# A 4 by 32 layout for the products of layer 1 in a DLRM interaction tower, with GpSimd's splits from the first slot on

## The chip, the cores and the metric

The program runs on the 8 cores of one Trainium2 chip; each core takes 256 of the 2048 samples and no core talks to another. The metric is the device time of the slowest core in microseconds (us). Cores 0 to 3 lie on one die, cores 4 to 7 on the other.

## What is computed

Per sample 39 embedding rows of 16 floats are gathered (`e`), go through two layers of a compressed interaction network, are summed over the 16 components, and go with 16 dense numbers through a small perceptron. Cut to what matters:

```python
def _cin_layer(h, h0, W, b):
    z = jnp.einsum('bhd,bmd->bhmd', h, h0)
    z = z.reshape(z.shape[0], -1, z.shape[-1])
    y = jnp.einsum('oc,bcd->bod', W, z) + b[None, :, None]
    return jax.nn.relu(y)
h0 = x                                   # (B, 39, 16), gathered
y0 = _cin_layer(h0, h0, W0, b0)          # 39*39 products -> 128
next_hidden, direct0 = (y0[:, :64, :], y0[:, 64:, :])
direct1 = _cin_layer(next_hidden, h0, W1, b1)   # 64*39 products -> 128
z = jnp.sum(jnp.concatenate([direct0, direct1], axis=1), axis=-1)
h = jnp.concatenate([z, dense_ctx], axis=1)
h = jnp.maximum(h @ W_top1 + b_top1, 0.0)
h = jnp.maximum(h @ W_top2 + b_top2, 0.0)
y = h @ W_top3
```

All of it is float32.

## The kernel before

**Tiles.** A core's 256 samples are cut into nine tiles (`SIZES`: 16, seven of 32, 16 samples). A tile of 32 samples has 32 x 16 = 512 columns. Rows on the partitions are products, columns are (sample, component).

**Jobs and slots.** Layer 0 of a tile is four jobs `("q", 0..3)`: squares of pair sums, made from a small matmul (`broadcast`, line 660: `bb<-xt,sel`) and a square on ScalarE (`squares`, lines 475 and 477). Layer 1 is ten jobs `("p", 0..9)` of two chunks of 128 product rows each: VectorE multiplies the broadcast features `xb` by the hidden half `y2` of layer 0 (`product`, line 572: `z<-xb,y`, 128 x 1024). Twenty chunks of 128 rows hold the 64 x 39 products: 64 partitions for one feature and 64 for another. Slot t runs layer 1 of tile t, layer 0 of tile t + 1 and the preparation of tile t + 2 (`("x", 0)`), in the order of the list `ORDER`: q0 q1 p0 p1 q2 p2 q3 p3 p4 x0 p5 p6 p7 p8 p9.

**Two ways to multiply.** TensorE takes a float32 job either *whole* (line 678, a float32 matmul that the chip runs as two records) or *split*: ScalarE writes the rounded high part `zh` (line 540), VectorE or GpSimd the rest `zl` (`split_low`, line 337), and TensorE multiplies high by high weights (688), high by low weights (690) and low by high weights (697). Which job goes which way is a table by slot (`by_slot`). In slots 0 to 2 (`t < POOL_FROM`, which is 3) `WHOLE_EARLY` holds: seven p jobs whole, no split on GpSimd. In slots 3 to 5 `WHOLE_FIRST` and `POOL_FIRST` hold: four whole, and GpSimd splits q2, p3, p5 and p7. Slots 6 and 7 have `WHOLE_LATE` and `POOL_LOW` (five splits on GpSimd).

**The lags.** TensorE weighs a job `LAG` = 5 places (3 in slot 0) after it was made; there are `NZ` = 7 buffers of `z`, so a product waits until the job seven places ago has been weighed. TensorE issues the broadcast of q0 of the next slot, which waits for `xt` of the tile after, ahead of the weighing of p5.

**The data's way.** GpSimd issues the ten indirect gathers of tile t + 3 in slot t, one behind each product p0 to p9 (line 422); from tile 6 on it also makes the low part of `xt` (`x_low`, line 343), behind its own splits, which VectorE does for the tiles before. SyncE's queue, in order, stores a gathered tile to DRAM (`store`, line 370), fetches it back with features on the partitions (`fetch`, line 376: `xf<-feature_rows`, the input of `x_high`, ScalarE line 467, which makes `xt`), and loads it broadcast (`load`, line 385: `xb<-feature_rows`, 20 DMAs a tile; `xb` has one buffer, so each pair of loads waits for the product of the tile before that read it). The loads, stores and fetches share one queue.

**Between the layers.** `layer0_out` (ScalarE, lines 488 to 490) writes relu(y0) of the hidden half twice, to partitions 0 to 63 and 64 to 127 of `y2` in PSUM, and the direct half to `r0`. VectorE sums `r0` and `r1` over the components (lines 577 and 582). The sum of line 582 stands once in every slot, at its sixth place, and is used below as the beat of the kernel.

## Time and profile before

| | us |
|---|---|
| median of 3 runs (268.1 to 270.31) | 270.09 |
| the profiled execution | 271.0 |
| its span on the slowest core (core 3) | 269.2 |
| TensorE busy | 205.5 (76%) |
| VectorE busy | 188.1 (70%) |
| ScalarE busy | 133.5 (50%) |
| GpSimd busy | 156.9 (58%) |

The profiled execution is 1.8 us longer than the span, which runs from the first to the last instruction of core 3, and 0.9 us above the median. Busy times of different engines overlap; what counts is which of them waits for which.

### The profile page before, as it was taken

The page shows a single profiled execution, that of the slowest core. Times are in us where ns is not written, and L with a number is a line of the kernel's source. Part 1 is how long each engine was busy: PE and PEld are TensorE (multiplying, and loading weights), DVE is VectorE, ACT ScalarE, POOL GpSimd, SP SyncE. Part 2 cuts the span into 40 slices and gives each one's busy share as a digit, 9 for nine tenths or more (in the row PEclk, how much of TensorE's full clock was granted, in tenths as well). Part 3 has the DMA queues.
Part 4 walks back from the last instruction along what each step waited for, and adds up shares of the span by engine and source line. Part 5 has one row for each costly group of instructions (what it writes and reads, how often), then busy time and mean ns, then how long its engine had stood idle before and what let it go on. Part 6 is the DMA issues. An engine that isn't in the chain of part 4 may idle for free.

```text
span 269.2 us, 2493 instructions; the slowest of 8 cores (252.5 to 269.2 us)
## 1 busy us (share of the span) xinstructions
PE 205.5 (76%) x771; PEld 144.3 (54%) x771; DVE 188.1 (70%) x187; ACT 133.5 (50%) x178; POOL 156.9 (58%) x113
## 2 busy tenths in 40 slices
PE   0044307598995999799589971799869999997996
PEld 0033206477662665476266640577457867764986
DVE  2013004689996996899299975589987999996911
ACT  1101006677815660973085808446845777463812
POOL 3777720447764556348479987955985376364400
PEclk9996755799999999999959998599959999999999
DMA  5383446579689999999999599969999999992000
GB/s 128 75 217 54 91 99 155 163 181 222 128 178 218 228 226 239 251 245 241 237 242 240 87 221 225 229 124 209 228 233 244 223 237 236 235 216 89 0 2 0
DMA packets 34243, 47.77 MB, mean 177 GB/s; under 512 B 17453, under 2 KB 24268, under 8 KB 34230
## 3 DMA queue, kind: packets, MB, share of 16 engines
q1 hardware_dynamic: 31238, 45.51, 72.8%
q0 software_dynamic: 2560, 0.66, 3.2%
q10 hardware_dynamic: 432, 1.45, 1.7%
q8 instruction: 6, 0.10, 0.2%
q14 instruction: 7, 0.06, 0.1%
HBM read 46.82 MB, written 0.66 MB: 176 GB/s over the span
## 4 chain that ended last, share of the span: by engine, by line
PE 28%; DMA 20%; POOL 15%; issue 15%; DVE 10%; another core or an unknown queue 6%; ACT 5%; SPq 1%; ACTq 0%; DVEq 0%; POOLq 0%
DMA xf<-feature_rows 8%; POOL xg L422 7%; DVE z L572 7%; POOL zl L337 7%; DMA xg<-in_table,idx 6%; DMA feature_rows<-xg 6%; PE y1p L678 5%; PE y1p L697 4%; PE y1p L688 3%; PE y1p L690 3%; PE bb L660 3%; ACT zh L540 2%; PE y0p L678 2%; DVE zl L337 1%
## 5 line engine op out<-in xcount | busy, mean ns | idle before, releaser
L422 POOL DMA_INDIRECT xg<-in_table,idx x80 | 94.3, 1179 | 56.7 <-DVE z L572 39.7
L572 DVE TENSOR_TENSOR z<-xb,y 128x1024 f32<-128x1024 f32 (+1 forms) x90 | 96.5, 1097 | 8.3 <-PE y1p L697 5.0
L337 POOL TENSOR_TENSOR zl<-z,zh 128x1024 fp32r<-128x1024 f32 (+1 forms) x25 | 58.0, 2318 | 36.9 <-ACT zh L540 24.0
L337 DVE TENSOR_TENSOR zl<-z,zh 128x1024 fp32r<-128x1024 f32 (+1 forms) x48 | 67.2, 1401 | 9.2 <-ACT zh L540 5.9
L678 PE MATMUL y1p<-z,w1s 128*128 128x512 f32 (+1 forms) x164 | 69.7, 552 | 0.8 <-ACT r L496 0.8
L540 ACT ACTIVATE zh<-z 128x1024 fp32r<-128x1024 f32 (+1 forms) x49 | 46.4, 961 | 30.5 <-DVE z L572 29.8
L660 PE MATMUL bb<-xt,sel 103*128 103x512 f32 (+1 forms) x61 | 27.4, 529 | 37.1 <-ACT z L475 12.7
L678 PEld LDWEIGHTS y1p<-z,w1s 128*128 128x128 f32 x164 | 31.2, 193 | 21.2 <-issue 16.3
L688 PE MATMUL y1p<-zh,ph 128*128 128x512 f32 (+1 forms) x98 | 41.9, 433 | 0.0
L475 ACT ACTIVATE z<-bb 128x1024 f32<-128x1024 f32 (+2 forms) x35 | 29.5, 845 | 24.2 <-remote 15.9
L660 PEld LDWEIGHTS bb<-xt,sel 103*128 103x128 f32 x61 | 13.4, 235 | 48.1 <-issue 32.4
L690 PE MATMUL y1p<-zh,pl 128*128 128x512 f32 (+1 forms) x89 | 34.8, 396 | 0.0
L697 PE MATMUL y1p<-zl,ph 128*128 128x512 f32 (+1 forms) x89 | 28.4, 393 | 2.7 <-POOL zl L337 2.4
L477 ACT ACTIVATE zh<-bb 128x1024 fp32r<-128x1024 f32 (+2 forms) x33 | 28.6, 867 | 0.0
L688 PEld LDWEIGHTS y1p<-zh,ph 128*128 128x128 f32 x98 | 20.2, 206 | 7.1 <-issue 3.8
L467 ACT ACTIVATE xt<-xf 39x512 fp32r<-39x512 f32 (+1 forms) x9 | 5.2, 579 | 35.2 <-DMA xf<-feature_rows 35.2
L690 PEld LDWEIGHTS y1p<-zh,pl 128*128 128x128 f32 x89 | 18.5, 208 | 5.1 <-issue 1.7
L697 PEld LDWEIGHTS y1p<-zl,ph 128*128 128x128 f32 x89 | 16.6, 199 | 8.1 <-POOL zl L337 4.1
L688 PE MATMUL y0p<-zh,qh 128*128 128x512 f32 (+1 forms) x48 | 19.0, 400 | 0.0
L690 PE MATMUL y0p<-zh,ql 128*128 128x512 f32 (+1 forms) x48 | 18.2, 381 | 0.0
L334 DVE TENSOR_TENSOR zh<-z,zh 32x512 fp32r<-32x512 f32 (+1 forms) x9 | 6.4, 709 | 16.8 <-ACT zh L477 16.5
L732 PE MATMUL bb<-qt,pairs 128*39 128x128 f32 x14 | 3.0, 405 | 16.1 <-issue 16.1
(73 smaller groups left out, 157.8 us busy)
## 6 DMA issues: line engine op xcount, KB each, us to landing
xb<-feature_rows SPq DMA_DIRECT2D x140, 256.0 KB
xb<-feature_rows SPq DMA_DIRECT2D x40, 128.0 KB
xg<-in_table,idx POOLq DMA_INDIRECT x80
w1s<-in_w ACTq DMA_DIRECT2D x2, 640.0 KB
feature_rows<-xg SPq DMA_DIRECT2D x7, 80.0 KB, 3.4
t1s<-in_t SPq DMA_DIRECT2D x1, 512.0 KB
t2s<-in_t SPq DMA_DIRECT2D x1, 512.0 KB
xf<-feature_rows SPq DMA_DIRECT2D x6, 78.0 KB
```

The costliest lines, as they stand in the source:

```text
L334: engine.tensor_tensor(zh[at], z[at], zh[at].bitcast(F32), ALU.subtract).then_inc(s_lo, 1)
L337: engine.tensor_tensor(zl[at], z[at], zh[at].bitcast(F32), ALU.subtract).then_inc(s_lo, 1)
L422: pool.indirect_dma_start(xg[:, k, :], None, table, bass.IndirectOffsetOnAxis(idx[:, k:k + 1], 0))\
L475: last = act.activation(z[at], added, ACT.Square)
L477: last = act.activation(zh[at], added, ACT.Square)
L540: act.activation(zh[at], z[at], ACT.Copy).then_inc(s_hi, 1)
L572: dve.tensor_tensor(z[at], xb[:, job[1], :, c], y2[:, t % 2, c].unsqueeze(1).to_broadcast([P, 2, cols(t)]), ALU.mult).then_inc(s_prod, 1)
L660: mm = pe.matmul(sums(t, job)[:, j, 0:cols(u)], sel[:, c * P:(c + 1) * P], xt[:, u % NX, 0:cols(u)], start=True, stop=True)
L678: mm = pe.matmul(y[:, c0], (qw if job[0] == "q" else w1s)[:, c, :], z[:, k, j, c0], start=(c == 0), stop=False)
L688: pe.matmul(y[:, c0], wh[:, c, :], high, start=(c == 0), stop=False)
L690: pe.matmul(y[:, c0], wl[:, c, :], high, start=False, stop=False)
L697: mm = pe.matmul(y[:, c0], (wl if last else wh)[:, c, :], zl[:, k, j, c0], start=False, stop=last)
```

## The change

Three things change.

1. **Layout of layer 1.** A chunk is now 4 features by 32 hidden rows (`XG`, `HB`). The hidden half is cut into two groups v = 0 and 1 of 32 rows (`NV`); jobs p0 to p4 are group 0 with features 0 to 39 (one is padding), jobs p5 to p9 group 1 with the same features. The broadcast features `xm` of a tile are therefore 10 rows of 512 columns per partition where `xb` had 20, and they serve both groups; `xm` has two buffers. Four DMAs load a tile (eight for tile 0) instead of twenty, and a load waits for the last product of the tile two before. Number and shape of the products and matmuls stay; the last chunk of a group uses 96 rows. The job p9 is now split into six matmuls where it had five.
2. **From layer 0 to layer 1.** `layer0_out` writes the rounded high part of the hidden half once to `yhl` (and relu of all 128 rows to `r0`), VectorE writes the low part to the other 64 partitions of `yhl` (`y_low`, a new instruction of 64 x 512), and TensorE spreads both into `y2` by a matmul with a selection matrix for each group (`spread`, two new matmuls a slot). `sel` has two more blocks of 128 columns and 128 rows.
3. **The table by slot.** `POOL_FROM` is 0: slots 0 to 2 take the lists of slots 3 to 5, so four p jobs are whole instead of seven and GpSimd splits q2, p3, p5 and p7 there.

The order in SyncE's queue is rewritten: store, wait, fetch, then the loads of a tile. Stage 1 and 2 of the perceptron write to other PSUM tiles. The diff, cut to its core:

```diff
-NP1 = (F + 1) // 2
+XG, HB = 4, 32
+NG1 = FPAD // XG
+NV = H0 // HB
+NP1 = NV * NG1
-POOL_FROM = 3
+POOL_FROM = 0
-TURN_AT = (4, 10)
-STORE_AT = 7
+TURN_AT = (4,)
+Y_LOW_AT = 14
+Y_SPREAD_AT = (14, 3)
...
-            def load(u, n):
-                if u >= 1:
-                    sp.wait_ge(s_prod, N_PROD[u - 1, ("p", n)])
-                for m in range(2):
-                    two = rows(u).rearrange("(f k s) d -> f k (s d)", f=FPAD // 2, k=2)[2 * n + m:2 * n + m + 1, :, :]
-                    sp.dma_start(xb[m * H0:(m + 1) * H0, n, :, 0:cols(u)], two.to_broadcast([H0, 2, cols(u)]))\
+            def load(u):
+                if u >= 2:
+                    sp.wait_ge(s_prod, N_PROD[u - 2, LAST_P])
+                for part, (g0, g1) in enumerate(load_parts(u)):
+                    for m in range(XG):
+                        one = rows(u).rearrange("(g m s) d -> m g (s d)", g=NG1, m=XG)[m:m + 1, g0:g1, :]
+                        sp.dma_start(xm[m * HB:(m + 1) * HB, u % 2, g0:g1, 0:cols(u)],
+                                     one.to_broadcast([HB, g1 - g0, cols(u)])).then_inc(s_load[u][part], 16)
...
+            for u in range(2, NT):
+                store(u)
...
                 sp.wait_ge(s_store[u % 2], 16 * (u // 2 + 1))
-                for n in range(NPJ):
-                    load(u, n)
...
+                fetch(u)
+                load(u)
...
-                act.activation(y2[0:H0, u % 2, c], y0p[0:H0, c], ACT.Relu, bias=bias0[0:H0, :])
-                act.activation(y2[H0:P, u % 2, c], y0p[0:H0, c], ACT.Relu, bias=bias0[0:H0, :]).then_inc(s_y2, 1)
-                act.activation(r0[H0:P, c], y0p[H0:P, c], ACT.Relu, bias=bias0[H0:P, :]).then_inc(s_r0, 1)
+                act.activation(yhl[hidden, c], y0p[hidden, c], ACT.Relu, bias=bias0[hidden, :])
+                act.activation(r0[:, c], y0p[:, c], ACT.Relu, bias=bias0[:, :]).then_inc(s_r0, 1)
...
+            def y_low(u):
+                dve.wait_ge(s_r0, u + 1)
+                c = slice(0, cols(u))
+                dve.tensor_tensor(yhl[direct, c], r0[hidden, c], yhl[hidden, c].bitcast(F32), ALU.subtract)\
+                   .then_inc(s_ylo, 1)
...
+            def spread(u, v):
+                pe.wait_ge(s_ylo, u + 1)
+                if u >= 1:
+                    pe.wait_ge(s_prod, N_PROD[u - 1, ("p", (v + 1) * NJV - 1)])
+                pe.matmul(y2[:, v, 0:cols(u)], sel[:, (NQ + v) * P:(NQ + v + 1) * P], yhl[:, 0:cols(u)],
+                          start=True, stop=True).then_inc(s_y2, 1)
...
+                if i < len(ZJ) and n == Y_SPREAD_AT[0] and t + 1 < NT:
+                    spread(t + 1, 0)
```

**TensorE at the end of a slot.** Before, behind the whole job p4 comes the broadcast of the next slot's q0 and then the six matmuls of the split job p5:

```order
L678 MATMUL y1p<-z,w1s 128x512 x2
L660 MATMUL bb<-xt,sel 128x512 x2
L688 MATMUL y1p<-zh,ph 128x512
L690 MATMUL y1p<-zh,pl 128x512
L688 MATMUL y1p<-zh,ph 128x512
L690 MATMUL y1p<-zh,pl 128x512
L697 MATMUL y1p<-zl,ph 128x512 x2
```

In the changed kernel (lines are those of its own text) the spread of the next tile's hidden rows stands between them:

```order
L705 MATMUL y1p<-z,w1s 128x512 x2
L688 MATMUL y<-yhl,sel 128x512
L679 MATMUL bb<-xt,sel 128x512 x2
L715 MATMUL y1p<-zh,ph 128x512
L716 MATMUL y1p<-zh,pl 128x512
L715 MATMUL y1p<-zh,ph 128x512
L716 MATMUL y1p<-zh,pl 128x512
L722 MATMUL y1p<-zl,ph 128x512 x2
```

The matmul of line 688 waits for `y_low`, which VectorE issues behind the product p9; the broadcast and the weighing of p5 are now queued behind it.

**GpSimd in slots 0 to 2.** Before, it issues 57 gathers in a row (tiles 0 to 5, and the first two of tile 6) before its first split:

```order
L428 ISA
L428 TENSOR_TENSOR idx<-idx_raw 128x80
L422 DMA xg<-in_table,idx 128x16 x57
L337 TENSOR_TENSOR zl<-z,zh 128x1024
L422 DMA xg<-in_table,idx 128x16 x2
```

Now the splits of slots 0 and 1 stand among the gathers:

```order
L434 DMA xg<-in_table,idx 128x16 x28
L351 TENSOR_TENSOR zl<-z,zh 128x1024
L434 DMA xg<-in_table,idx 128x16
L351 TENSOR_TENSOR zl<-z,zh 128x2x256
L434 DMA xg<-in_table,idx 128x16 x2
L351 TENSOR_TENSOR zl<-z,zh 128x2x256
L434 DMA xg<-in_table,idx 128x16 x2
L351 TENSOR_TENSOR zl<-z,zh 128x2x256
L434 DMA xg<-in_table,idx 128x16 x4
L351 TENSOR_TENSOR zl<-z,zh 128x1024
```

Twelve splits have moved ahead of the gathers of tiles 3 to 5 that follow them.

**SyncE's queue in one slot.** Before, a tile's store stands behind sixteen loads (of the tile two before it), and its fetch behind four more:

```order
L385 DMA xb<-feature_rows 64x1024 x16
L370 DMA feature_rows<-xg 128x10x16
L385 DMA xb<-feature_rows 64x1024 x4
L376 DMA xf<-feature_rows 39x512
L385 DMA xb<-feature_rows 64x1024 x16
```

Now:

```order
L400 DMA xm<-feature_rows 32x10x512 x4
L384 DMA feature_rows<-xg 128x10x16
L390 DMA xf<-feature_rows 39x512
L400 DMA xm<-feature_rows 32x10x512 x4
L384 DMA feature_rows<-xg 128x10x16
```

The fetch follows the store with nothing between, and the loads ahead of the store are four of 640 KB.

## Rows read from the trace of the kernel before

**Rows 1.** Cores: span and mean granted clock, the medians of the two dies.

```profile
die 0 (median of its cores): 268.2 us, clock 0.906
die 1 (median of its cores): 254.7 us, clock 0.939
```

**Rows 2.** Windows, core 3, cut at the beats: from:to, length, busy (count), clock, DMA.

```profile
72.20:95.70 23.50, 20.67 (x66) 12.07 (x65) 20.76 (x21) 12.20 (x16) 13.62 (x10) 1.00 0.92 195
95.70:121.50 25.80, 23.54 (x78) 14.34 (x77) 22.36 (x23) 14.78 (x19) 12.54 (x10) 1.00 1.01 241
121.50:151.50 30.00, 25.40 (x81) 16.70 (x80) 23.53 (x21) 15.78 (x20) 22.92 (x14) 0.89 0.99 227
151.50:182.30 30.80, 21.44 (x67) 14.13 (x66) 21.96 (x19) 14.34 (x19) 24.14 (x16) 0.83 0.86 181
182.30:210.60 28.30, 25.06 (x83) 17.26 (x82) 24.90 (x18) 17.92 (x22) 19.50 (x10) 0.88 1.00 229
210.60:230.90 20.30, 20.30 (x88) 14.92 (x87) 19.79 (x19) 15.41 (x23) 13.17 (x7) 1.00 1.01 236
230.90:247.90 17.00, 15.64 (x60) 9.90 (x58) 14.83 (x18) 8.24 (x11) 8.49 (x4) 1.00 0.76 184
```

**Rows 3.** Timeline of ScalarE: start, duration, line, then idle before and releaser.

```profile
107.90 0.63 ACT L467 ACTIVATE xt<-xf 39x512 fp32r<-39x512 f32 x1 [7.69 <-DMA xf<-feature_rows]
134.07 0.63 ACT L467 ACTIVATE xt<-xf 39x512 fp32r<-39x512 f32 x1 [9.72 <-DMA xf<-feature_rows]
161.67 0.63 ACT L467 ACTIVATE xt<-xf 39x512 fp32r<-39x512 f32 x1 [7.30 <-DMA xf<-feature_rows]
```

**Rows 4.** Timeline of GpSimd in the same turn of the loop.

```profile
135.73 2.38 POOL L337 TENSOR_TENSOR zl<-z,zh 128x1024 fp32r<-128x1024 f32 x1 [4.59 <-ACT zh L540]
...
148.09 2.00 POOL L422 DMA_INDIRECT xg<-in_table,idx  x1 [0.27 <-issue]
...
163.32 2.35 POOL L337 TENSOR_TENSOR zl<-z,zh 128x1024 fp32r<-128x1024 f32 x1 [1.19 <-ACT zh L540]
```

**Rows 5.** Timeline of SyncE's queue in the same turn.

```profile
152.25 0.38 SPq L370 DMA_DIRECT2D feature_rows<-xg  x1
152.67 2.52 SPq L385 DMA_DIRECT2D xb<-feature_rows  x4
155.29 0.54 SPq L376 DMA_DIRECT2D xf<-feature_rows  x1
```

**Rows 6.** The splits `zl` on VectorE alone, same windows: busy (count), clock, DMA.

```profile
95.70:121.50 25.80, 8.51 (x7) 1.00 1.01 241
121.50:151.50 30.00, 9.48 (x6) 0.89 0.99 227
151.50:182.30 30.80, 8.34 (x6) 0.83 0.86 181
182.30:210.60 28.30, 10.86 (x5) 0.88 1.00 229
```

**Rows 7.** Timeline of VectorE: the end of slot 2, start, duration, line.

```profile
108.56 0.69 DVE L343 TENSOR_TENSOR xt<-xf,xt 39x512 fp32r<-39x512 f32 x1 [2.94 <-ACT xt L467]
...
111.55 1.22 DVE L337 TENSOR_TENSOR zl<-z,zh 128x1024 fp32r<-128x1024 f32 x1
112.80 0.68 DVE L577 TENSOR_REDUCE htb<-r 64x32 f32<-64x512 f32 x1
```

**Rows 8.** Chain that ended last, steps of TensorE: start, time, tile, line, count.

```profile
216.03 1.72 PE y1p L678 x4
222.27 0.47 PE y1p L697 x2
```

**Rows 9.** Waits: who for whom, us in total, times, longest.

```profile
PE bb L660 <- DVE xt L343: 12.2, 4, 4.2
PE bb L660 <- POOL xt L343: 11.2, 2, 8.0
ACT xt L467 <- DMA xf<-feature_rows: 35.2, 5, 9.7
ACT z L475 <- remote: 15.9, 1, 15.9
```

More of the change, by code:

```diff
@@ L116, in order, with load_parts, parts @@
     return ORDER_FIRST if t == 0 else ORDER
+def load_parts(u):
+    return ((0, 2), (2, NG1)) if u == 0 else ((0, NG1),)
+def parts(job):
+    return [(c, k0, slice(0, LEFT if job[0] == "p" and c % NG1 == NG1 - 1 else P)) for k0, c in enumerate(chunks(job))]
 def tile_of(t, job):
@@ L198, in selections @@
     sel[LOW_AT:LOW_AT + F] = sel[0:F]
+    for v in range(NV):
+        for row in range(P):
+            h = v * HB + row % HB
+            sel[h, (NQ + v) * P + row] = sel[H0 + h, (NQ + v) * P + row] = 1
     return sel
@@ L390, in _ @@
             turn(1, range(TURN_AT[0]))
-            for u in range(NT):
+            sp.wait_ge(s_store[0], 16)
+            load(0)
+            turn(1, range(TURN_AT[0], NG[1]))
+            store(1)
+            sp.wait_ge(s_store[1], 16)
+            load(1)
+            for u in range(2, NT):
+                store(u)
                 if u == TOP_LOAD_AT:
@@ L626, in _ @@
                         x_low(dve, t + 2)
+                    if n == Y_LOW_AT and t + 1 < NT:
+                        y_low(t + 1)
                     if n == Y1_AT + 2 and t >= 1:
@@ L676, in weigh @@
                         pe.wait_ge(s_prod, N_PROD[t, job])
-                    for j, c in enumerate(chunks(job)):
-                        mm = pe.matmul(y[:, c0], (qw if job[0] == "q" else w1s)[:, c, :], z[:, k, j, c0], start=(c == 0), stop=False)
+                    for c, k0, r in parts(job):
+                        mm = pe.matmul(y[:, c0], (qw if job[0] == "q" else w1s)[r, c, :], z[r, k, k0, c0],
+                                       start=(c == 0), stop=(job[0] == "p" and c == NP1 - 1))
                     mm.then_inc(s_main, 1)
@@ L685, in weigh @@
                     return
-                for j, c in enumerate(chunks(job)):
-                    high = zh[:, k, j, c0]
-                    pe.matmul(y[:, c0], wh[:, c, :], high, start=(c == 0), stop=False)
-                    if c != NP1 - 1 or job[0] == "q":
-                        pe.matmul(y[:, c0], wl[:, c, :], high, start=False, stop=False)
+                for c, k0, r in parts(job):
+                    pe.matmul(y[:, c0], wh[r, c, :], zh[r, k, k0, c0], start=(c == 0), stop=False)
+                    pe.matmul(y[:, c0], wl[r, c, :], zh[r, k, k0, c0], start=False, stop=False)
                 if on_pool(t, job):
@@ L694, in weigh @@
                     pe.wait_ge(s_lo_v, N_LO_V[t, job])
-                for j, c in enumerate(chunks(job)):
-                    last = job[0] == "p" and c == NP1 - 1
-                    mm = pe.matmul(y[:, c0], (wl if last else wh)[:, c, :], zl[:, k, j, c0],
-                                   start=False, stop=last)
+                for c, k0, r in parts(job):
+                    mm = pe.matmul(y[:, c0], wh[r, c, :], zl[r, k, k0, c0],
+                                   start=False, stop=(job[0] == "p" and c == NP1 - 1))
                 mm.then_inc(s_main, 1)
@@ L797 @@
     qa, qb = (x.reshape(NQ, P, L0).transpose(1, 0, 2) for x in (qa, qb))
-    w1 = a["L0_rec_W1"].reshape(L0, H, F).transpose(2, 1, 0)
-    w1 = w1[[m for k in range(NP1) for m in features(k)]].reshape(NP1, P, L0).transpose(1, 0, 2)
+    w1 = a["L0_rec_W1"].reshape(L0, NV, HB, F)
+    w1 = np.concatenate([w1, np.zeros((L0, NV, HB, FPAD - F), w1.dtype)], axis=3)
+    w1 = w1.reshape(L0, NV, HB, NG1, XG).transpose(4, 2, 1, 3, 0).reshape(P, NP1, L0)
     t1 = a["W_top1"]
```

81 lines of the change are left out of this document (38 added, 43 removed).

## The prediction

> **What bounds the kernel now.** I read the cores first. Core 3 sets the time with 269.2 us; its die stands at 268.2 (median) and the other at 254.7 [rows 1]. The difference is one wait at the start: ScalarE's first square waits 15.9 us for something the profile does not name [rows 9]. The change leaves what stands there as it was, so I keep it in both kernels. All sums are made against the profiled execution: 269.2 us of span and 1.8 us around it, 271.0, which lies 0.9 above the median of 270.09.
>
> Next the windows, cut at the sum that stands once in every slot [rows 2]. The five beats from slot 1 to slot 6 take 23.5, 25.8, 30.0, 30.8 and 28.3 us, 138.4 together; the sixth takes 20.3 and the seventh (a last tile of half the size) 17.0. In the first five the DMA engines are busy 86 to 101% and VectorE 20.8 to 24.9 us of each beat; in the sixth VectorE and TensorE are busy throughout. So a beat of full work without waits is about 20 us, and the first five have 37 us of waiting in them (138.4 less 5 x 20.3).
>
> Then the waits: ScalarE waits 35.2 us for the fetched features `xf`, and TensorE's broadcast of q0 23.4 us for the low part of `xt` that comes out of them [rows 9]. The timelines show the loop behind it. From one `x_high` to the next (134.07 to 161.67) are 27.6 us [rows 3]. In it GpSimd takes from 135.73 to 150.1 for two splits and five gathers until the last gather of the tile is out [rows 4]; then SyncE stores at 152.25, fetches at 155.29, and `xf` lands at about 161.6 [rows 5, 3]. That is 16.0 us on the engines and 11.6 on the way through DRAM. So two things set the beat: the DMA queue, and GpSimd, whose own work in that turn (135.73 to 163.32, less a wait of 1.19) is 26.4 us: ten gathers and four splits [rows 4]. In the first two beats GpSimd has no splits (13.62 and 12.54 us busy [rows 2]) and the queue alone makes the beat.
>
> **What the change takes away.** *Loads.* A tile's 20 loads of 256 KB are 5.24 MB; at the 241 GB/s of the second beat [rows 2] that is 21.7 us, a whole beat. Now 4 loads of 640 KB make 2.62 MB, 10.9 us at that rate. The rate of DMAs of 32 partitions with runs of 2 KB is not in the trace. The nearest: loads of the half tile, in runs of 1 KB, which fill most of the DMA of the seventh beat, 184 GB/s with the engines 76% busy, and the 241 GB/s of runs of 4 KB. Between them a tile takes 10.9 to 14.2 us, either way far below a beat, so I take no cost. *The way through DRAM.* The fetch stood behind four loads, 1.05 MB or 4.4 us; they are gone from between. The four new loads are issued when the product p9 is done, about 8 us ahead of the last gather (in this turn at 140), and drain in 11 us, just when the store comes. 11.6 us become about 7 to 8. *Whole jobs.* In slots 1 and 2 three jobs go from whole, 1.72 us for four records, to split, six matmuls of 0.235 us or 1.41 [rows 8]: 0.9 us of TensorE a slot. *Splits on VectorE*: 6 become 5 in slots 1 and 2, 1.2 us.
>
> **What it adds.** *To VectorE*: `y_low`, 64 x 512, like the 0.69 us of line 343 [rows 7]. *To TensorE*: two spreads and the sixth matmul of p9, 3 x 0.235 = 0.7 us a slot; its sum in slots 1 and 2 stays about level. *To ScalarE*: three more high parts in slots 1 and 2, about 0.8 us each by the mean of the second beat (14.78 over 19), less one copy; it has 5 to 16 us free in every beat [rows 2]. *To GpSimd*: twelve splits of 2.4 us (three of them half) in slots 0 to 2, about 26 us in all. *A lock.* Beside GpSimd's splits VectorE's own `zl` get longer: 8.51 us for 7 before them (1.22 each), then 9.48, 8.34 and 10.86 us for 6, 6 and 5 [rows 6]: 28.7 us against 17 x 1.22 = 20.7, so 2.6 us a beat. This now starts in slot 0.
>
> The Trainium skill says against this part of the change (SBUF — State Buffer, SBUF: two separate sides) that VectorE and GpSimd share one pair of ports as an exclusive lock: a VectorE operation with two SBUF inputs and a GpSimd operation that reads SBUF never run together, one waits for all of the other. Taken at its word, 9.5 us of splits moved to GpSimd in a beat would cost VectorE up to 9.5 us; by that the early beats would be over 30 us. The rows show 2.6, since most of VectorE's time goes to products, whose second input is PSUM.
>
> *A wait that moves.* TensorE's broadcast of q0 waited for `xt`; now the spread stands ahead of it and waits for `y_low`, behind the product p9. In slot 2 `xt` was done at 109.25, and `y_low`, put ahead of the sum at 112.80, would end at about 113.5 [rows 7]: TensorE starts again 4.2 us later. Behind it are queued the broadcast, the weighing of p5 and so, through the seven buffers, VectorE's next p0. From the end of `y_low`: a spread 0.24, a broadcast 0.47 and six matmuls 1.41 make 2.1 us; with the hand-overs (0.03 us from ScalarE's `xt`, 107.90 + 0.63, to VectorE's at 108.56 [rows 3, 7]) and the tails of the matmuls I estimate 2.4. VectorE has a sum (0.68) and a split (1.22) to do meanwhile, so it stands about 0.5 us a beat.
>
> **The beat after.** VectorE: 20.3 + `x_low` 0.69 (in the sixth beat GpSimd does it) + `y_low` 0.69 + lock 2.6 + wait 0.5 = 24.8 us. GpSimd: 26.4 as in the turn above, or with the cheaper gathers of the first two beats (13.1 for ten [rows 2], ten gaps of 0.27 and four splits of 2.38 [rows 4]) 25.3. GpSimd is just ahead of VectorE as the bound; I take 25.5. Five beats: 127.5 instead of 138.4, **-10.9 us**: nothing in the first beat (+2), nothing in the second, all of it in the third to fifth.
>
> **The rest.** Start: the hidden rows take one more step on VectorE and one on TensorE, 0.69 + 0.24 for a full tile, with hand-overs **+1.0** at most; the wider `sel` lies under the wait of 15.9. Beats six and seven are full on VectorE and TensorE [rows 2], so `y_low`, 0.7 us of matmuls and the moved wait come on top: 1.2 and, the tile being half, 0.9, **+2.1**. The last tile is unchanged. Sum: -10.9 + 1.0 + 2.1 = -7.8 us, 263.2 against the profiled execution, 262.3 against the median. I say 263.
>
> **Rivals.**
> *A, the lock and GpSimd don't bind (chance 0.2).* The long gathers (2.00 us at 148.09 [rows 4]) and long splits come from the backlog after a late `xf`; with `xf` early they vanish and the beat is VectorE's floor, 20.3 + 1.4 + 0.5 = 22.2. Five of them are 111: -27.4 + 3.1, or 246. For it: the sixth beat had five splits on GpSimd and no long `zl`. Against: it had no gathers.
> *B, GpSimd alone makes the beat (0.18).* All five beats are then 26.4 to 27.6, 132 to 138: -6.4 to -0.4, + 3.1: 267 to 273, no change. For it: 24.14 us busy of 30.8 [rows 2], waits of 1.19 only. Against: gathers in the early beats were cheaper.
> *C, slower: the moved wait (0.2).* TensorE stands at the spread. It has 22 us of work a beat (by the durations of [rows 8]: four whole jobs 6.9, six split 8.5, layer 0 4.5, seven broadcasts 1.6, two spreads 0.5) and already stood 12.2 + 11.2 us for `xt` in six slots [rows 9], 3.9 each. If the 4.2 us come on top of these, a beat is 22 + 3.9 + 4.2 = 30.1, five are 150.5, +12.1 + 3.1: 285; with half of the 4.2, 28.0 a beat, 275. It decides from the point where TensorE stands over 5.7 us a beat (27.7, the mean now, less 22). Against: it weighs five places behind, so it catches up while VectorE sums and splits; 4.2 of the wait is time it had no work for.
>
> **How the numbers follow.** Forecast 0.42 (its own range 259 to 268), A 0.2, B 0.18, C 0.2. Range 250 to 276: it leaves out the lower part of A and the upper part of C. A measurement of this kernel tells 1%, 267.4 and 272.8, from no change. Faster by over 1%: forecast, A and a little of B, 0.62; within 1%: most of B, 0.18; slower: C, 0.2.
>
> **What would show it.** Beats of 25 to 26 us with DMA about half busy; ScalarE's wait for `xf` down from 35.2 to under 15 us; VectorE's `zl` at 1.4 to 1.8 us on average from slot 1 on; GpSimd busy over 20 us in the first beats; TensorE's longest waits at the spread instead of the broadcast. It is wrong if the first two beats are clearly longer than 26 (B or C) or all five under 24 (A), or if the first square no longer waits 15.9 us, which would take up to 13.5 us (268.2 less 254.7) off both kernels.

## The result and the profile after

| | before | after |
|---|---|---|
| median, both measured in one batch (5 runs each) | 270.31 us (268.1 to 271.71) | 303.1 us (301.9 to 308.88) |
| ratio, 95% interval | | 1.1239 [1.1175, 1.1303] |
| profiled execution, its span | 271.0, 269.2 on core 3 | 301.9, 300.1 on core 6 |
| TensorE, VectorE, ScalarE, GpSimd busy | 205.5, 188.1, 133.5, 156.9 us | 227.2, 202.5, 134.0, 181.8 us |

The changed kernel is 12% slower, 40 us above the forecast of 263 and far outside the range. In some executions of either kernel one die is granted a lower clock and takes longer: the ratios and intervals leave these executions out, the medians keep them. The two dies now end together:

```profile
die 0 (median of its cores): 293.1 us, clock 0.870
die 1 (median of its cores): 295.0 us, clock 0.852
```

The page has the bytes of the DMA engines (47.77 MB before) and the chain that ended last:

```profile
DMA packets 29482, 26.89 MB, mean 90 GB/s; under 512 B 15228, under 2 KB 19380, under 8 KB 29470
## 4 chain that ended last, share of the span: by engine, by line
DMA 37%; POOL 19%; DVE 17%; PE 16%; issue 5%; ACT 3%; SPq 1%; ACTq 0%
```

So the loads were halved as meant, and still the chain runs over DMAs for 37% of the span. The windows of core 6, cut at the beats as in [rows 2]; the columns after the length are PE, PEld, DVE, ACT, POOL busy (count), the granted TensorE clock, the DMA share and GB/s:

```profile
71.90:106.60 34.70, 22.41 (x71) 14.83 (x70) 24.31 (x22) 13.34 (x17) 23.04 (x15) 0.80 0.71 147
106.60:132.40 25.80, 22.52 (x82) 15.09 (x81) 24.46 (x21) 15.18 (x19) 21.74 (x13) 1.00 0.66 110
132.40:161.10 28.70, 25.05 (x81) 16.94 (x80) 23.02 (x22) 14.88 (x19) 23.06 (x16) 0.88 0.59 96
161.10:192.10 31.00, 24.96 (x81) 16.87 (x80) 23.42 (x19) 14.98 (x19) 23.20 (x15) 0.83 0.57 101
192.10:220.00 27.90, 23.96 (x81) 16.44 (x80) 23.48 (x19) 15.96 (x21) 20.99 (x10) 0.92 0.54 92
220.00:250.30 30.30, 26.38 (x88) 19.10 (x86) 24.21 (x20) 14.07 (x20) 12.37 (x6) 0.74 0.38 73
250.30:274.20 23.90, 21.11 (x72) 14.45 (x70) 16.16 (x18) 8.82 (x13) 8.53 (x4) 0.77 0.00 0
```

The first five beats are 148.1 us (138.4 before, 127.5 forecast), the sixth 30.3 (20.3), the seventh 23.9 (17.0), and what follows it 25.9 (21.3). With a start that is level (71.9 and 72.2) that is 9.7 + 10.0 + 6.9 + 4.6 = 31 us.

Not all of the 31 us is waiting. From about 216 us on, cores 6 and 7 are granted a clock of 0.81 even where TensorE is busy without a gap (core 6, 268 to 273 us), and cores 2 and 3 from about 240 on; cores 0, 1, 4 and 5 come back to 1.00. No run here shows what takes them there. The sixth and seventh beat on core 1:

```profile
221.60:247.70 26.10, 22.66 (x88) 16.33 (x87) 23.18 (x20) 14.32 (x21) 12.41 (x6) 0.93 0.40 75
247.70:270.80 23.10, 18.71 (x72) 12.83 (x70) 16.25 (x19) 8.88 (x14) 8.53 (x4) 0.93 0.00 0
```

Core 1 ends at 293.1 us, 25 after its 267.9 in the kernel before: 3.1 us at the start, 9.1 in the five beats (144.6 and 135.5), 5.9 in the sixth, 6.0 in the seventh, 1.0 behind it. That is the safer measure of what the change itself costs. The other 7 us of core 6 hang together with the lower clock, and the 303.1, in whose five executions the slowest core has a mean clock of 0.80 to 0.84, may hold some of them too.

In no beat are the DMA engines busy over 71%, and in no beat is an engine busy throughout: where rows 2 had a full queue, there is now waiting. TensorE's busy time is 22.5 us in the beat with the clock at 1.00 and about 25 in those at 0.83 and 0.88, for the same matmuls. Some waits of core 6 (who for whom, us in total, times, longest), to be held against [rows 9]:

```profile
ACT xt L479 <- DMA xf<-feature_rows: 51.3, 7, 14.3
PE y L688 <- DVE yhl L593: 34.0, 8, 10.8
DVE z L586 <- PE y1p L722: 11.5, 9, 2.9
```

Two of them matter: the wait for `xf`, 51.3 us, and the new wait of TensorE's spread for `y_low`, 34.0. The 35.2 us of [rows 9] are of core 3; on the same core the wait for `xf` goes from 39.4 to 51.3 (core 6) and from 35.2 to 30.3 (core 3), so it is not longer everywhere. The first, in SyncE's queue of core 6, in slots 5 and 6:

```profile
194.47 0.38 SPq L384 DMA_DIRECT2D feature_rows<-xg  x1
198.15 0.32 SPq L390 DMA_DIRECT2D xf<-feature_rows  x1
207.19 4.07 SPq L400 DMA_DIRECT2D xm<-feature_rows  x4
211.31 1.75 SPq L384 DMA_DIRECT2D feature_rows<-xg  x1
227.06 0.31 SPq L390 DMA_DIRECT2D xf<-feature_rows  x1
```

The last tile's store is issued at 211.31, right behind four loads of 640 KB, and the fetch can go only at 227.06: 15.7 us for 40 KB (the last tile is half), where the pair at 194.47 and 198.15 took 3.7 for 80 KB. This looks like the reason for the sixth beat of 30.3 us; f1, below, speaks against it. It happens at the start too: tile 1's four loads (34.09) stand before the last gather of tile 2 (issued 35.18, landed 48.64), and the store (48.64) and fetch (56.20) follow it.

The second is TensorE at the spread, in the fourth beat (start, duration, then idle before and releaser in brackets):

```profile
171.05 1.88 PE L705 MATMUL y1p<-z,w1s 128*128 128x512 f32 x4
178.12 0.80 PE L688 MATMUL y<-yhl,sel 128*128 128x512 f32 x1 [5.19 <-DVE yhl L593]
179.76 1.19 PE L679 MATMUL bb<-xt,sel 103*128 103x512 f32 x2 [0.85 <-POOL xt L357]
180.75 0.63 PE L715 MATMUL y1p<-zh,ph 128*128 128x512 f32 x1
181.18 0.63 PE L716 MATMUL y1p<-zh,pl 128*128 128x512 f32 x1
...
185.98 0.39 PE L715 MATMUL y1p<-zh,ph 128*128 128x512 f32 x1
186.21 0.40 PE L716 MATMUL y1p<-zh,pl 128*128 128x512 f32 x1
```

It stands 5.19 us; then its matmuls start 0.43 us apart (180.75 to 181.18) and not 0.23 as they do from 185.3 on (185.98 to 186.21). VectorE makes `y_low` (line 593) and then stands, since it needs the buffer that the weighing of p5 frees:

```profile
177.37 0.70 DVE L593 TENSOR_TENSOR yhl<-r,yhl 64x512 fp32r<-64x512 f32 x1
178.81 1.89 DVE L351 TENSOR_TENSOR zl<-z,zh 128x1024 fp32r<-128x1024 f32 x1
183.61 1.22 DVE L586 TENSOR_TENSOR z<-xm,y 128x1024 f32<-128x1024 f32 x1 [2.91 <-PE y1p L722]
```

That gives three suspects, and the experiments are about them: **the queue** (loads ahead of store and fetch), **the spread** (TensorE's wait, moved to the end of the slot), and **the splits** (GpSimd's work beside the gathers).

### The profile page after: what moved, and what is told of

Same layout as the page of the kernel before. It is cut to its first block, busy times and chain, and to the rows that moved or that the text cites. A ratio compares the mean times of both kernels' runs of the same rounds, so it can differ in the third digit from the quotient of the medians.

```text
span 300.1 us, 2404 instructions; the slowest of 8 cores (285.1 to 300.1 us)
## 1 busy us (share of the span) xinstructions
PE 227.2 (76%) x816; PEld 163.9 (55%) x816; DVE 202.5 (67%) x190; ACT 134.0 (45%) x178; POOL 181.8 (61%) x125
## 3 DMA queue, kind: packets, MB, share of 16 engines
q1 hardware_dynamic: 26478, 24.64, 44.7%
## 4 chain that ended last, share of the span: by engine, by line
DMA 37%; POOL 19%; DVE 17%; PE 16%; issue 5%; ACT 3%; SPq 1%; ACTq 0%
DMA xg<-in_table,idx 18%; POOL xg L434 14%; DMA feature_rows<-xg 13%; DVE z L586 7%; DVE zl L351 6%; POOL zl L351 5%; DMA xf<-feature_rows 4%; PE y1p L715 3%; PE y1p L716 3%; PE y1p L722 2%; PE y1p L705 2%; DVE yhl L593 2%; ACT zh L551 2%; PE y0p L743 1%; SPq L400 1%
## 5 line engine op out<-in xcount | busy, mean ns | idle before, releaser
L351 POOL TENSOR_TENSOR zl<-z,zh 128x1024 fp32r<-128x1024 f32 (+1 forms) x37 | 83.5, 2256 | 72.6 <-ACT zh L551 43.2
L586 DVE TENSOR_TENSOR z<-xm,y 128x1024 f32<-128x1024 f32 (+1 forms) x90 | 96.9, 1097 | 21.8 <-PE y1p L722 11.5
L434 POOL DMA_INDIRECT xg<-in_table,idx x80 | 92.8, 1160 | 22.4 <-issue 17.8
L715 PE MATMUL y1p<-zh,ph 128*128 128x512 f32 (+1 forms) x116 | 52.3, 454 | 10.4 <-ACT zh L551 10.4
L705 PE MATMUL y1p<-z,w1s 128*128 128x512 f32 (+2 forms) x128 | 58.8, 584 | 0.8 <-ACT r L507 0.8
L716 PE MATMUL y1p<-zh,pl 128*128 128x512 f32 (+1 forms) x116 | 48.4, 421 | 0.0
L722 PE MATMUL y1p<-zl,ph 128*128 128x512 f32 (+1 forms) x116 | 38.2, 415 | 2.9 <-POOL zl L351 2.7
L715 PEld LDWEIGHTS y1p<-zh,ph 128*128 128x128 f32 x116 | 27.0, 233 | 19.0 <-ACT zh L551 10.8
L705 PEld LDWEIGHTS y1p<-z,w1s 128*128 128x128 f32 (+1 forms) x128 | 25.4, 201 | 17.5 <-issue 13.2
L679 PE MATMUL bb<-xt,sel 103*128 103x512 f32 (+1 forms) x61 | 27.1, 527 | 10.4 <-DVE xt L357 9.3
L688 PE MATMUL y<-yhl,sel 128*128 128x512 f32 (+1 forms) x18 | 9.1, 514 | 34.0 <-DVE yhl L593 34.0
L479 ACT ACTIVATE xt<-xf 39x512 fp32r<-39x512 f32 (+1 forms) x9 | 5.2, 583 | 61.7 <-DMA xf<-feature_rows 51.3
L716 PEld LDWEIGHTS y1p<-zh,pl 128*128 128x128 f32 x116 | 26.7, 231 | 6.1 <-issue 1.5
L722 PEld LDWEIGHTS y1p<-zl,ph 128*128 128x128 f32 x116 | 24.1, 221 | 9.2 <-POOL zl L351 4.7
L679 PEld LDWEIGHTS bb<-xt,sel 103*128 103x128 f32 x61 | 14.8, 251 | 17.4 <-issue 11.7
## 6 DMA issues: line engine op xcount, KB each, us to landing
xm<-feature_rows SPq DMA_DIRECT2D x28, 640.0 KB, 13.9
```

Source lines behind the costliest of these rows:

```text
L351: engine.tensor_tensor(zl[at], z[at], zh[at].bitcast(F32), ALU.subtract).then_inc(s_lo, 1)
L434: pool.indirect_dma_start(xg[:, k, :], None, table, bass.IndirectOffsetOnAxis(idx[:, k:k + 1], 0))\
L586: dve.tensor_tensor(z[at], xm[:, t % 2, 2 * j:2 * j + 2, c], y2[:, v, c].unsqueeze(1).to_broadcast([P, 2, cols(t)]), ALU.mult).then_inc(s_ ...
L679: mm = pe.matmul(sums(t, job)[:, j, 0:cols(u)], sel[0:KX, c * P:(c + 1) * P], xt[:, u % NX, 0:cols(u)], start=True, stop=True)
L688: pe.matmul(y2[:, v, 0:cols(u)], sel[:, (NQ + v) * P:(NQ + v + 1) * P], yhl[:, 0:cols(u)], start=True, stop=True).then_inc(s_y2, 1)
L705: mm = pe.matmul(y[:, c0], (qw if job[0] == "q" else w1s)[r, c, :], z[r, k, k0, c0], start=(c == 0), stop=(job[0] == "p" and c == NP1 - 1))
```

## The experiments

Each result is the median of its runs, with its lowest and highest; the kernel before gave 270.8, 270.6, 269.7, 271.9 and 270.5 us in the five batches.

**1. One suspect at a time.** *e1_table_back*, the changed kernel with the old table:

```diff
-POOL_FROM = 0
+POOL_FROM = 3
```

> The changed kernel with POOL_FROM back at 3, so with the new layout and queue and the old table by slot. Theory Q (the burst of four loads of 640 KB ahead of the gathers, the store and the fetch makes every xf late): the table is a side matter, the time falls by at most 8 us from 303.1, to 295 to 303; ScalarE's wait for xf stays over 40 us. Theory G (GpSimd's twelve early splits push the gathers back and so make the early beats long): the beats of slots 1 to 3 fall back to 23.5 to 26 us (34.7 for the first in the changed kernel), and the time falls by 12 us or more, to 291 or less. Theory S (TensorE stands at the spread): as Q, no change in the late beats.

298.95 us (294.85 to 299.54), ratio to before 1.1019 [1.0861, 1.1176]: 4.2 us less, as the first theory allows. *e2_small_first*: the loads of a tile go behind the next tile's store and fetch.

```diff
             sp.wait_ge(s_store[1], 16)
-            load(1)
             for u in range(2, NT):
                 store(u)
+                sp.wait_ge(s_store[u % 2], 16 * (u // 2 + 1))
+                fetch(u)
+                load(u - 1)
...
-                sp.wait_ge(s_store[u % 2], 16 * (u // 2 + 1))
-                fetch(u)
-                load(u)
+            load(NT - 1)
```

> The changed kernel with SyncE's queue in another order: the store and the fetch of a tile are issued before the four loads of the tile before it, from tile 2 on (and the loads of the perceptron's weights behind them). Theory Q: xf comes early; ScalarE's wait for xf falls from 51.3 us to under 20, the beat of slot 6 from 30.3 us to about 22 to 24, the store of the last tile lands in about 3 us instead of 15.7, and the time falls by 20 us or more, to 283 or less. Theory S: TensorE still stands at the spread; the beats stay at 25 us or more, the time falls by less than 8 us, to 295 or more. Theory G: the late beats change, the first two keep 34.7 and 25.8 us.

289.49 us (288.7 to 290.87), 1.0762 [1.0674, 1.0851]: 13.6 us less, between what the two theories said (20 or more, under 8). On core 3, the slowest, the wait for `xf` is nearly gone, that at the spread is not, and VectorE now waits for the loads themselves:

```profile
PE y L688 <- DVE yhl L593: 20.8, 8, 3.6
DVE z L586 <- DMA xm<-feature_rows: 19.2, 4, 8.7
ACT xt L479 <- DMA xf<-feature_rows: 6.0, 2, 4.9
```

*e3_spread_later*: the first spread behind the broadcast of q0 instead of ahead of it.

```diff
+                    if t >= 1 and ZJ[i - 1][0] == t - 1:
+                        spread(t, 0)
...
-                if i < len(ZJ) and n == Y_SPREAD_AT[0] and t + 1 < NT:
-                    spread(t + 1, 0)
```

> The changed kernel with the first spread of a tile moved in TensorE's order behind the broadcast of the next slot's q0 instead of ahead of it; TensorE stands there as before for y_low but has issued q0's broadcast. Theory S in the form that the broadcast queued behind the spread is what costs: q0's squares come 3 to 5 us earlier in every slot and the time falls by 8 us or more, to 295 or less. Theory Q: xf is late all the same, and the time changes by less than 3 us.

300.92 us (297.58 to 306.3), no change that can be told from 303.1: it is not the broadcast alone that the wait holds up. The weighing of p5 still stands behind the spread here. *e4_table_alone*: the kernel before with `POOL_FROM = 0`.

> The kernel before with POOL_FROM at 0 and nothing else: the table part of the change alone. Theory G: the twelve splits on GpSimd put the gathers back, the beats of slots 1 to 3 grow from 23.5 and 25.8 to 28 to 30 us, and the kernel is 6 to 12 us slower than before. Theory Q and S: the table alone is worth little, within 4 us of the kernel before.

280.38 us (279.93 to 281.29), 9.6 above before. TensorE now waits for the low parts that GpSimd makes (2.4 us in all before):

```profile
PE y1p L697 <- POOL zl L337: 15.8, 12, 2.1
```

What follows: the queue's order gives 13.6 us in the changed kernel and the table costs 9.6 in the kernel before. The 13.6 is an upper figure, since part of the 303.1 is clock (above): on core 3, to which the lower clock came late, the profiled span fell by 6.3 us, from 293.4 to 287.1.

**2. The spread, and pairs.** *f1_spread_deferred*: the changed kernel, the first spread behind the weighing of p5 and p6 (of the next place for the last tile), so that TensorE has jobs to weigh while `y_low` is made.

```diff
-                if i < len(ZJ) and n == Y_SPREAD_AT[0] and t + 1 < NT:
-                    spread(t + 1, 0)
+                if i < len(ZJ) and t >= 1 and ZJ[i - (2 if t < NT - 1 else 1)][0] == t - 1 and ZJ[i - 1][0] == (t if t < NT - 1 else t - 1):
+                    spread(t, 0)
```

> The changed kernel with the first spread of a tile two jobs later in TensorE's order, behind the weighings of p5 and p6 (one job later for the last tile). Theory S (the wait at the spread holds back four weighings whose products are ready, and TensorE can't make them up): the seventh beat, which has neither loads nor gathers, falls from 23.0 us to 17 to 19, the waits at the spread from 34 us to under 12, the time by 5 to 12 us, to 291 to 298. Against it: if xf alone sets the beats, the seventh keeps its 23 and the time stays within 3 us of 303.

290.18 us (287.3 to 296.28), 1.0725 [1.0643, 1.0807]: 12.9 us less, an upper figure like e2's. The seventh beat fell to 21.5 us only, where 17 to 19 was expected. The five beats stay long (146.7 us on core 7, the slowest; 140.8 to 150.0 over the cores of the changed kernel). But the sixth is 22.6 us, though the last tile's store and fetch are as far apart as ever:

```profile
209.04 3.00 SPq L384 DMA_DIRECT2D feature_rows<-xg  x1
222.79 0.31 SPq L390 DMA_DIRECT2D xf<-feature_rows  x1
```

In e2 this pair is 1.9 us apart and the sixth beat is 24.6. So the late last fetch alone does not lengthen the sixth beat by more than about 2 us; with the spread in its place it is 24.6 or more. *f2_both*, the edits of e2 and f1 together:

> The same, and the store and the fetch ahead of the loads in SyncE's queue as in e2. If the queue and the spread are two separate losses: each gives what it gives alone, 13.6 us for the queue and what f1 shows for the spread; sixth beat 20 to 21, seventh 17 to 18, time 276 to 282. If the one only covers the other: within 3 us of e2, 287 to 291.

285.71 us (284.88 to 287.9), 1.0588 [1.048, 1.0696]. Alone they gave 13.6 and 12.9 us, together 17.4, which neither theory had: not two separate losses, and not one. *f3_both_old_table*, f2 with `POOL_FROM = 3`:

> The same with POOL_FROM back at 3. The table alone cost the kernel before 9.6 us and the changed one 4.2; with xf early GpSimd's queue is what is left in the early beats, so 5 to 10 us less than f2: 267 to 275, level with the kernel before or slightly better. If the early beats are bound by the layout itself (VectorE with y_low, TensorE with the spreads): within 3 us of f2.

275.85 us (270.91 to 277.93), another 9.9 us. *f4_wait_alone* puts nothing of the new layout into the kernel before, only the wait: TensorE waits for the product p9 ahead of the broadcast of the next q0.

```diff
+                if i < len(ZJ) and ZJ[i][1] == LAST_P and ZJ[i][0] + 1 < NT:
+                    pe.wait_ge(s_prod, N_PROD[ZJ[i]])
```

> The kernel before with one wait added and nothing else: behind its weighing of p4 TensorE waits until VectorE has made the product p9 of the slot, where the changed kernel waits for y_low one instruction later. Theory S: this wait alone lengthens the seventh beat from 17.0 to 21 to 23 us and the sixth from 20.3 to 23 to 25, and the kernel by 10 us or more. By the prediction, in which TensorE had no work in that time, by less than 3 us.

278.84 us (278.15 to 280.01), 1.0299 [1.0217, 1.0381]: the moved wait alone costs the kernel before 8.2 us (10 or more was expected).

```profile
PE bb L660 <- DVE z L572: 18.2, 5, 7.1
```

In the seventh beat no gather and hardly a transfer runs, and it goes from 17.0 to 22.4 us on the slowest core (20.9 to 22.4 over all), where the changed kernel has 23.9, or 23.0 on core 1. The sixth goes from 20.3 to 22.0. The five beats before them do not change, 137.8 us against 138.4: whatever sets their pace (I take it to be the queue of twenty loads), the wait lies under it.

**3. What is left in slots 3 to 5.** In f3 the fourth beat was still 32.8 us: the spread stood behind a broadcast that waited for GpSimd's low part of `xt`. *g1_xlow_vector* is f3 with that part made by VectorE (and the last tile's two spreads one and two places later):

```diff
-X_POOL = 6
+X_POOL = NT
```

> The changed kernel with the small transfers first, the spread later and the old table (f3: 275.9 us), and in addition x_low of tile 6 and later on VectorE instead of GpSimd, and the last tile's two spreads two jobs later as well. Theory (GpSimd, full with gathers and splits in slots 3 to 5, delivers the low part of xt 8 to 9 us late, and the first spread, queued behind the broadcast that waits for it, holds VectorE 9.6 us): the beat of 32.8 us falls to 26 to 27, the wait for xt from GpSimd is gone, the seventh beat falls from 21.4 to 18 or 19, and the time is 262 to 270. Rival (the transfers or GpSimd's splits themselves make that beat): it stays at 30 or more, and the time is 272 to 276.

272.15 us (271.07 to 273.05), 1.0132 [1.0073, 1.0191]. VectorE's wait for the spread fell from 13.9 to 0.6 us in all, the time by only 3.7 at most (f3 spreads over 270.9 to 277.9): that is the rival's range, not the 262 to 270 of the theory. The wait was there, and something else took its place. *g2_before_xlow_vector*, the same number in the kernel before:

> The kernel before, with x_low of tile 6 and later on VectorE instead of GpSimd. It asks whether the gain of g1, if there is one, belongs to the new layout or would be had without it. If the late low part of xt (11.2 us of TensorE's waits in before) binds there too: 262 to 267. If the queue of twenty loads a tile binds: 269 to 273, no change.

269.67 us (267.29 to 272.59), 0.9997 [0.9953, 1.0041]: nothing. *g3_no_early_splits* is g1 with `POOL_FROM = 6`, and *g4_before_no_early_splits* the kernel before with it:

> As g1, but GpSimd takes no split before slot 6: seven whole jobs in slots 3 to 5 as well. Theory (GpSimd's splits beside the gathers are what is left of the long beats once the queue is in order): all five beats come to 22.5 to 25 us, and the time is 3 to 10 us under g1. Rival (TensorE, with seven whole jobs, or the gathers' own way bounds these beats): the same as g1 within 2 us.

> The kernel before, with no split on GpSimd before slot 6. If GpSimd's splits beside the gathers made the beats of 30.0, 30.8 and 28.3 us, these fall to about 26 (what the queue alone allows in the second beat) and the time to 258 to 264. If the queue of twenty loads makes them: 268 to 272.

264.42 (255.24 to 268.91) and 264.68 us (262.73 to 269.62), four runs each, too wide to tell one from the other; so both were measured again.

**4. The three apart, with nothing else late.** *h1_no_early_splits_again* and *h2_before_no_splits_again* are g3 and g4:

> The kernel of g3 again (new layout, small transfers first, spreads two jobs later, x_low on VectorE, no split on GpSimd before slot 6), timed in five rounds beside h2. If the halved loads are worth something once nothing else is late: 255 to 262, at least 3 us under h2. If the loads of before were hidden in any case: the same as h2 within 2 us, both about 264.

> The kernel of g4 again (the kernel before, no split on GpSimd before slot 6), in five rounds beside h1. 263 to 266 by the four runs of g4; with the queue of twenty loads as the only bound its beats would be about 24 to 26.

h1: 258.0 us (256.62 to 263.12), 0.9461 [0.9414, 0.9508]. h2: 264.22 us (261.32 to 265.68), 0.9691 [0.9633, 0.9749]. The new layout, with everything around it put right, is 6.2 us under the old one with the same table, and 5.4% under the kernel before, of which the table alone (h2) is 3.1%. How much of the 6.2 us belongs to the layout is not shown: the old layout was not given the small transfers first, nor `x_low` on VectorE together with this table. *h3_after_no_early_splits* is the changed kernel with `POOL_FROM = 6` and nothing else:

> The changed kernel with one number changed: no split on GpSimd before slot 6. If GpSimd's splits are a loss of their own in the changed kernel (f2 to f3 showed 9.9 us, g1 to g3 7.7, e1 only 4.2): 283 to 292. If the order of the queue and the moved wait make it all: 296 to 303.

293.68 us (293.35 to 296.7), 1.0801 [1.0741, 1.0862], 9.4 less than 303.1, just outside the range that was expected. *h4_spread_at_its_place* is h1 with the spreads where the change put them:

> The kernel of h1 with one thing undone: the spreads stand where the change put them, behind p4 and ahead of the weighing of p5. Theory (the moved wait is a loss of its own, 8.2 us in the kernel before by f4): 6 to 12 us over h1, TensorE's wait for the spread 15 to 25 us in all, the seventh beat 22 to 23. Rival (with early fetches and a free GpSimd TensorE catches up, as the prediction had it): within 2 us of h1.

290.26 us (288.68 to 291.49), 1.0681 [1.0631, 1.073]: the place of a 0.24 us matmul is worth 32 us here, far more than the 6 to 12 that I expected. *h5_queue_as_changed* is h1 with the queue's order of the change:

> The kernel of h1 with one thing undone: the order in SyncE's queue is again that of the change (the loads of a tile ahead of the next store and fetch). Theory (the burst of 2.6 MB ahead of store and fetch is a loss of its own, 13.6 us by e2): 265 to 275, ScalarE's wait for xf back at over 25 us. Rival (the late xf only hurt because the broadcast stood behind other waits; with these gone it is covered): 258 to 262.

275.21 us (272.37 to 277.81), 17.2 over h1 (14 to 16 by the faster two of its four runs), with 62.1 us of waits for `xf`.

The eight corners together; in the right column all but the first row also have `x_low` on VectorE, and the last two rows the last tile's spreads later:

| us | splits as changed | no split on GpSimd before slot 6 |
|---|---|---|
| queue and spread as changed | 303.1 | 293.7 (h3) |
| small transfers first | 289.5 (e2) | 290.3 (h4) |
| spread later | 290.2 (f1) | 275.2 (h5) |
| both | 285.7 (f2) | 258.0 (h1) |

Undoing one of the three gives 9 to 14 us (4.2 for the early splits alone, e1), undoing the third behind the other two 17 to 32; of the 27.7 from f2 to h1 some 4 are `x_low` and the last spreads (f3 to g1). The five beats alone, on the slowest core of each profile, leave out the sixth and seventh and nearly all of the clock of 0.81: 148.1 us in the changed kernel (144.6 on core 1); 141.6, 146.7 and 149.2 with one undone (e2, f1, h3); 143.4 with the spread alone left as the change had it (h4), 140.8 with the splits alone (f2, `x_low` on GpSimd too), 132.5 with the queue alone (h5); 121.4 with none (h1). So each of the three alone makes these beats long, the spread the most, and together they come to little more than the longest of them.

**How the spread costs 6 us a slot.** h4 and h1 on the same core 1, four beats each, columns as above (on core 6 it is 3.3 us a beat); first h4:

```profile
101.20:129.30 28.10, 24.61 (x75) 14.81 (x74) 22.08 (x21) 12.18 (x16) 12.79 (x10) 0.94 0.66 122
129.30:158.70 29.40, 25.90 (x75) 15.42 (x74) 22.17 (x21) 12.22 (x17) 12.79 (x10) 0.88 0.55 97
158.70:186.90 28.20, 24.70 (x75) 14.65 (x74) 22.07 (x21) 12.20 (x16) 12.77 (x10) 0.94 0.50 85
186.90:217.20 30.30, 26.79 (x78) 15.99 (x77) 24.08 (x22) 14.91 (x18) 6.85 (x4) 0.89 0.80 160
```

and h1:

```profile
97.70:119.90 22.20, 21.58 (x70) 12.85 (x69) 21.75 (x22) 10.33 (x13) 12.79 (x10) 1.00 0.72 130
119.90:143.10 23.20, 23.20 (x77) 14.34 (x77) 21.93 (x22) 12.54 (x16) 12.78 (x10) 1.00 0.70 124
143.10:165.00 21.90, 21.90 (x72) 13.30 (x71) 21.68 (x22) 11.11 (x15) 12.77 (x10) 1.00 0.79 131
165.00:188.60 23.60, 23.60 (x79) 14.65 (x79) 22.93 (x22) 14.94 (x19) 9.49 (x5) 1.00 0.77 136
```

In h1 TensorE is busy 22.6 us of a beat of 22.7, at full clock (VectorE 22.1): there is no slack in which it could make up a stand. In h4 it has 25.5 us of a beat of 29.0. TensorE and VectorE of h4 at the end of one slot:

```profile
169.01 1.88 PE L705 MATMUL y1p<-z,w1s 128*128 128x512 f32 x4
174.40 0.50 PE L688 MATMUL y<-yhl,sel 128*128 128x512 f32 x1 [3.50 <-DVE yhl L593]
174.74 0.94 PE L679 MATMUL bb<-xt,sel 103*128 103x512 f32 x2
175.48 3.27 PE L705 MATMUL y1p<-z,w1s 128*128 128x512 f32 x4
```

```profile
173.66 0.68 DVE L593 TENSOR_TENSOR yhl<-r,yhl 64x512 fp32r<-64x512 f32 x1
...
178.84 1.22 DVE L586 TENSOR_TENSOR z<-xm,y 128x1024 f32<-128x1024 f32 x1 [2.52 <-issue]
...
184.32 1.22 DVE L586 TENSOR_TENSOR z<-xm,y 128x1024 f32<-128x1024 f32 x1 [0.86 <-PE y1p L705]
186.93 0.69 DVE L603 TENSOR_REDUCE hta<-r 128x32 f32<-128x512 f32 x1 [1.38 <-ACT r L507]
188.76 1.23 DVE L351 TENSOR_TENSOR zl<-z,zh 128x1024 fp32r<-128x1024 f32 x1 [1.15 <-ACT zh L489]
```

TensorE stands 3.5 us, then runs the job p5 in 3.27 us, where p4 took 1.88. From `y_low`'s end at 174.34 to VectorE's p0 at 178.84 are 4.5 us. VectorE waits four times, 2.52 + 0.86 + 1.38 + 1.15 = 5.9 us, while TensorE works off what it owes; this beat is 28.2 us, and h1's of the same slot 21.9.

## Why the prediction was wrong

**The step that failed is "A wait that moves".** It said that the time TensorE stands for `y_low` is "time it had no work for", that the weighing catches up, and that VectorE loses 0.5 us a beat and the kernel little more. The runs put 8.2 us on it in the kernel before (f4), nearly all in the sixth and seventh beats, for which I had 2.1 in all; and 32 in the mended one (h4 to h1), 6.3 us a beat on core 1. Three things in that step were wrong. *TensorE had work*: p5 to p8 were waiting to be weighed, and once the spread stands behind p5 and p6 TensorE weighs in that very time and hardly stands (2.3 us for `y_low` in all of h1 on its slowest core, 27.8 in h4). *The clock*: I costed from `y_low` to the next p0 at full speed, 2.4 us; it measures 4.5 in h4, since TensorE runs at half clock after the stand. *The slack*: by my own sum TensorE has 22 us of work in the beat of 25.5, so 3.5 to spare, less than the 4.2 it was to stand; I wrote the numbers down in rival C and did not set them against the forecast. The windows show 22.5 us at full clock and 25 where it stood.

**Rival C had this mechanism, and came nearest by luck in part.** It gave a beat of 30.1 and 285 us; the five beats came to 29.6 on average. But it made the 30.1 of 22 us of work and 8.1 of standing, and core 6 has 23.8 us busy and 5.8 without work, of which the first beat alone, 34.7 us long with a stand of 10.8, takes 12.3. It had nothing of the queue or of the splits, each of which makes the five beats long by itself (h5, f2), and not the slow clock. It also took over my 2.1 us for the sixth and seventh beats, where 17 came on core 6 and 12 on core 1.

**"The way through DRAM" failed as well, and it began with a misreading.** The gather at 148.09 in [rows 4] is not the last of its tile but the first of the next: a slot's ten gathers end with the one behind p9, at 145.85 to 147.83. So the turn of 27.6 us was 13.8 us on the engines and 13.8 on the way through DRAM, not 16.0 and 11.6. From the last gather issued to `x_high`, tiles 3 to 7 took 16.5 us on average before (core 3), 14.8 and 13.1 in the changed kernel (cores 6 and 3; 10.4 to 18.4), where I forecast 7 to 8. I saw the new loads, in my own words, drain "just when the store comes", and put nothing on it. They hold up the gathers first: on core 6 the store, which waits for the gathers, goes 6.0 to 9.9 us after the last of them was issued (tiles 3 to 7), and in e2, with the loads issued behind the fetch, 2.9 to 3.1 us for four of these five tiles (6.9 for tile 4). There the whole way is 9.8 us on average. At the start it took 22 us on core 6, for the last tile 26, of which the store alone 15.7. The queue's order costs up to 13.6 us (e2) or 17.2 (h5 to h1) against small transfers first. That the burst is worse than the twenty single loads of before is not shown: the way is no longer now than it was.

**The rate of the loads** is at the slow end of my bounds of 10.9 to 14.2 us a tile or beyond. The second beat moves 110 GB/s with the engines 66% busy, that is 167 at full, where the loads of before had 241 at 1.01; the other beats make 163 to 207. SyncE's queue alone (24.64 MB in 44.7% of the span, 45.51 MB in 72.8% before) makes 184 GB/s at full, 232 before, and 2.62 MB take 14.3 us by it. This sets no beat.

**The splits** were costed at a level of GpSimd, 25.3 to 26.4 us a beat. For the first two beats of e4 that holds (26.5 and 26.9). But the early ones cost 4.2 us (e1), 9.6 (e4) and 9.9 (f2 to f3), all of them 9.4 in the changed kernel (h3) and 14.2 from g1 to h1. In e4 one sees what GpSimd delivers late being waited for: TensorE for `zl` 15.8 us, 2.4 before. The broadcast waits for `xt` up to 8.9 there, but did so up to 8.0 before. The pairing where they cost nothing is e2 to h4, in which the spread sets the beat anyway. `POOL_FROM` moves jobs between whole and split as well, so these prices are of the table as a whole.

**The start** came out level for the wrong reason. The wait of 15.9 us that I kept in both kernels is one of cores 0 to 3; core 6, now the slowest, has it in neither kernel, and its first beat still begins at 71.9 us, against 59.2 on the same core before (70.4 to 72.1 on the four cores of its die, 57.6 to 59.2 before). `xt` of tile 2 is there at 58.73 and was at 49.41, behind tile 1's loads. In h1 core 6 begins at 68.9, with VectorE waiting 11.2 us for `xm` at 63.2, so this loss of some 10 us is not mended there. On cores with the long wait it is -2 to +5 us, around the +1.0 that was forecast.

**What held**: the bytes fell as said, the DMA engines are 54 to 71% busy in the five beats, GpSimd is busy 22 us in the early beats, `zl` on VectorE is 1.53 us on average in them (39.74 us for 26; 1.4 to 1.8 was said), and TensorE's longest waits are at the spread. With the queue, the spread and the table put right the beats of h1 are 22 to 23.6 us on core 1, near the 22.2 that rival A gave; but h2, the old layout with the same table, has 122.3 us in the five beats where h1 has 121.4 (slowest cores), so little of this is owed to the halved loads.

**The lock between VectorE and GpSimd** is in this trace whole. Core 6, VectorE and then GpSimd:

```profile
202.66 3.38 DVE L351 TENSOR_TENSOR zl<-z,zh 128x1024 fp32r<-128x1024 f32 x1 [0.75 <-ACT zh L551]
205.96 1.21 DVE L586 TENSOR_TENSOR z<-xm,y 128x1024 f32<-128x1024 f32 x1
```

```profile
202.57 2.37 POOL L351 TENSOR_TENSOR zl<-z,zh 128x1024 fp32r<-128x1024 f32 x1
205.02 2.14 POOL L357 TENSOR_TENSOR xt<-xf,xt 39x512 fp32r<-39x512 f32 x1
```

VectorE's split starts 0.09 us after GpSimd's and takes 3.38 us: 2.28 until that one ends, and 1.10 of its own. GpSimd's `xt` then takes 2.14 us where it took 1.27 at 178.35: 1.02 until VectorE's split ends, and 1.12 of its own. The product at 205.96, with one input in PSUM, runs beside it undisturbed. The Trainium skill says so (SBUF — State Buffer, SBUF: two separate sides): an operation of VectorE with two SBUF inputs and one of GpSimd that reads SBUF exclude each other for their whole length. The trace agrees for single pairs; the sum over a beat is small, because products are not touched: 8 us over the five beats. `y_low` is one more such operation, 0.69 us alone and up to 2.40 (at 234.87) beside a split, on the path that TensorE waits for.

## What to carry to other kernels

A wait that an in-order engine takes earlier in its program costs what is queued behind it: list the jobs that are ready at that moment, and set the standing time against the engine's slack in the beat you forecast. Put the instruction that waits behind as much ready work as its consumers allow; here two jobs later was worth 32 us once nothing else was late. In the five beats of the kernel before, which were long for other reasons, the same wait cost nothing. Fewer and larger transfers halve the bytes and can still delay the small ones beside them: store and fetch go first, the bulk behind. And when three losses overlap, undoing one shows a third of it or less; judge a layout only with the others put right, and give the old one the same.
